# Router statistics ahead of the preceding routing, scores first in the last period, first weights rounded in two pieces

## The edit

In VectorE's program, the router statistics of batch p - 1 and their normalization stand at the end of period p, ahead of the routing of batch p - 2; before, they stood at the start of period p + 1. The last period has an order of its own on TensorE, ScalarE and VectorE: both groups of scores, the turns back of `h`, the ranks, then the turns back of the gated part, whose addition to x follows the routing. In `wide_blocks` the first weights are rounded in two pieces (those for the first product, those for the second), with the rows' copy between them, and `w_ready` counts pieces.

```diff
@@ -2118,7 +2118,7 @@
                     load_rows(n + 1, s + 1)
                 v = next_set(i, s)
                 if s % NB1 == 0 and v is not None:
-                    load_set(sp, A, env, 1, v, 0, w_loaded, lambda: sp.wait_ge(w_ready, v))
+                    load_set(sp, A, env, 1, v, 0, w_loaded, lambda: sp.wait_ge(w_ready, v * 2))
                 sp.wait_ge(ysb_done, 2 * n + 2 + 2)
                 sp.dma_start(dst[bass.ds(n * BLK, BLK), :].rearrange("(t p) d -> p t d", p=R), ysb[0:R, s % 2]
                              ).then_inc(y_stored[s % 2], 16)
@@ -2133,9 +2133,8 @@
 
                 for q, c in enumerate(PIECES):
                     pool.wait_ge(w_hi, 2 * (v - 1) + q + 1)
-                    i = pool.tensor_tensor(w_part[par][:, 1, c], staging[:, c], w_part[par][:, 0, c].bitcast(F32),
-                                           ALU.subtract)
-                i.then_inc(w_ready, 1)
+                    pool.tensor_tensor(w_part[par][:, 1, c], staging[:, c], w_part[par][:, 0, c].bitcast(F32),
+                                       ALU.subtract).then_inc(w_ready, 1)
 
             def body(n, i, s):
                 v = next_set(i, s)
@@ -2174,7 +2173,7 @@
             def opening(n, i, s):
 
                 if s % NB1 == 0:
-                    pe.wait_ge(w_ready, i * 2 + s // NB1 + 1)
+                    pe.wait_ge(w_ready, (i * 2 + s // NB1) * 2 + 1)
                 pe.wait_ge(hT_done, (n + 1) * KD)
                 gate(n, s, 0)
 
@@ -2189,6 +2188,8 @@
                 if not last(n):
                     transposes(n + 1, *after(i, s))
                 w = w_part[s // NB1 % 2]
+                if s % NB1 == 0:
+                    pe.wait_ge(w_ready, (i * 2 + s // NB1) * 2 + 2)
                 for j in range(KD):
                     pe.wait_ge(yT_done, n * KD + j + 1)
                     for k in range(FK):
@@ -2230,8 +2231,11 @@
             def round_a(n, f):
                 act.wait_ge(a_ready, n * FK + f + 1)
                 act.activation(aT[:, 0, f, :], gp[f % NA][:, 0:BLK], ACT.Copy).then_inc(a_hi, 1)
-            round_set0(act, env, 1)
-            copy_hT(0)
+            act.wait_ge(env["set0_loaded"], SET0_LOADED[1])
+            for q, c in enumerate(PIECES):
+                act.activation(w_part[0][:, 0, c], staging[:, c], ACT.Copy).then_inc(env["set0_hi"], 1)
+                if q == 0:
+                    copy_hT(0)
             silu(0, 0)
 
             def body(n, i, s):
@@ -2261,8 +2265,12 @@
                     dve.wait_ge(hT_hi, n * KD + j + 1)
                     dve.tensor_tensor(hT[:, 1, j, :], tp[j][:, 0:BLK], hT[:, 0, j, :].bitcast(F32), ALU.subtract
                                       ).then_inc(hT_done, 1)
-            rest_of_set0(dve, env, 1).then_inc(w_ready, 1)
-            rest_of_hT(0)
+            for q, c in enumerate(PIECES):
+                dve.wait_ge(env["set0_hi"], 1 + q + 1)
+                i = dve.tensor_tensor(w_part[0][:, 1, c], staging[:, c], w_part[0][:, 0, c].bitcast(F32), ALU.subtract)
+                i.then_inc(w_ready, 1)
+                if q == 0:
+                    rest_of_hT(0)
             added = iter(range(NT))
 
             def take(k):
@@ -2384,9 +2392,10 @@
         UB = TPB // 2
         PERIODS = range(BATCH + 2)
 
-        fills = [f for p in PERIODS for f in
+        fills = [f for p in PERIODS[:-1] for f in
                  [(k, q * UB + u) for u in range(UB) for k, q in (("h", p - 2), ("gated", p - 2), ("sum", p)) if 0 <= q < BATCH]
                  + ([("rec", (p - 1) * UB + u) for u in range(UB)] if 0 <= p - 1 < BATCH else [])]
+        fills += [(k, (BATCH - 1) * UB + u) for k in ("h", "gated") for u in range(UB)]
         fill_of = {f: i for i, f in enumerate(fills)}
 
         def wait_bank_free(pe, i):
@@ -2489,11 +2498,12 @@
                         i = pe.transpose(ltp[k][:, t * P:(t + 1) * P], xl[:, t, k * P:(k + 1) * P], ident[:, :])
                     i.then_inc(xl_used, 1)
 
-            def turn_back(gg, u):
+            def turn_back(gg, u, kinds=("h", "gated")):
 
                 if u == 0:
                     pe.wait_ge(lT_done, (gg + 1) * 2 * KD)
-                for kind, src in (("h", lT), ("gated", gT)):
+                for kind in kinds:
+                    src = {"h": lT, "gated": gT}[kind]
                     i = fill_of[kind, gg * TPG // 2 + u]
                     wait_bank_free(pe, i)
                     for t in range(2):
@@ -2517,6 +2527,7 @@
             def scores(gg):
 
                 b, g = divmod(gg, NGB)
+                pe.wait_ge(lT_done, (gg + 1) * 2 * KD)
                 if b > 0 and g == 0:
                     pe.wait_ge(lg_read, b)
                     pe.wait_ge(rk_read, b)
@@ -2562,6 +2573,15 @@
                 if p >= 2:
                     turn_xl(g0)
                     turn_xl(g0 + 1)
+                if p == BATCH + 1:
+                    scores(g0)
+                    scores(g0 + 1)
+                    for u in range(UB):
+                        turn_back(g0 + 2 * u // TPG, u % (TPG // 2), ("h",))
+                    ranks(p - 2)
+                    for u in range(UB):
+                        turn_back(g0 + 2 * u // TPG, u % (TPG // 2), ("gated",))
+                    continue
                 for u in range(UB):
                     g = g0 + 2 * u // TPG
                     if p >= 2:
@@ -2663,6 +2683,14 @@
                 if p < BATCH:
                     for t in range(TPG):
                         weigh(p, t)
+                if p == BATCH + 1:
+                    for g in range(NGB):
+                        norm_router(p - 2, g)
+                        copy_lT(p - 2, g)
+                    exponentials(p - 2)
+                    for u in range(UB):
+                        keep(p - 2, u)
+                    continue
                 if L:
                     norm_router(p - 2, 0)
                     copy_lT(p - 2, 0)
@@ -2902,11 +2930,8 @@
             n = counter()
             for k in range(KD):
                 coefficients(dve, env | dict(coef=coef), scratch, k, coef_step, n)
-            for p in PERIODS:
+            for p in PERIODS[:-1]:
                 C, R, L = p < BATCH, 0 <= p - 1 < BATCH, p >= 2
-                if L:
-                    router_stats(p - 2)
-                    norm_columns(p - 2, norm_L)
                 if R:
                     scan(p - 1)
                 for u in range(UB):
@@ -2927,8 +2952,14 @@
                     take_logits(p - 2)
                 if R:
                     add_recurrence(p - 1)
+                    router_stats(p - 1)
+                    norm_columns(p - 1, norm_L)
                 if L:
                     route(p - 2)
+            take_logits(BATCH - 1)
+            route(BATCH - 1)
+            for u in range(UB):
+                add_gated(BATCH - 1, u)
 
 
 def last_results(nc, env, out):
```

## The computation

```python
x = x + gb * ffn0(layernorm(x) * (1 + cb) + sb)     # combine two experts' results a token
h = layernorm(x) * (1 + ca) + sa
x = x + ga * recurrence(h)                          # per channel, scan over 1024 steps
h = layernorm(x) * (1 + cb) + sb
logits = h @ router_w.T                             # 8 experts
p, idx = top_k(softmax(logits), 2); p = p / sum(p)
rank = running count of an expert's tokens over all batches
keep = rank < capacity                              # 1281 slots an expert
buf[idx, rank] = h                                  # dispatch
out_buf = silu(buf @ w1) @ w2                       # experts, F = 1024
x = x + gb * (sum(p * out_buf[idx, rank] * keep) + h)
```

## The kernel as it stood

| | before |
|---|---|
| median of 3 runs | 2076.97 us (2073.08 to 2078.88) |
| profiled execution | 2075.51 us, span 2073.8 us |
| TensorE busy | 1621.7 us (78%) |
| VectorE busy | 1276.2 us (62%) |
| ScalarE busy | 884.3 us (43%) |
| GpSimd busy | 632.6 us (31%) |
| sends of tokens (L2445), all four batches | 65.0 us in 64 issues |

### Profiler output for the unedited kernel

The page is one execution under the profiler, slowest core; times in us unless marked ns, Lnnn a source line. Parts: engine busy times, 40 slices in busy tenths (PEclk is TensorE's granted clock), DMA queues, the critical chain, the costliest instruction groups (busy, mean ns, idle before and its releaser), DMA issues. The chain is left out here.

```text
span 2073.8 us, 26748 instructions
## 1 busy us (share of the span) xinstructions
PE 1621.7 (78%) x8992; PEld 1279.3 (62%) x8992; DVE 1276.2 (62%) x2584; ACT 884.3 (43%) x1533; POOL 632.6 (31%) x426
## 2 busy tenths in 40 slices
PE   5989897955999269999999635542399999999870
PEld 2434353513888268888888424432399999989870
DVE  4767676764675757777777489995234343343465
ACT  1675747561433135454444225432245343453320
POOL 4002020001144634333344456445211100111246
PEclk8989798986988679999999856765699999999985
DMA  8400000000011544444443411002213222122225
GB/s 293 178 1 2 1 0 0 1 1 30 1 41 41 188 137 152 150 138 140 139 148 117 148 54 54 28 34 72 93 37 91 75 92 75 41 85 75 77 71 165
DMA packets 116797, 169.27 MB, mean 82 GB/s; under 512 B 9960, under 2 KB 84584, under 8 KB 116592
## 3 DMA queue, kind: packets, MB, share of 16 engines
q1 hardware_dynamic: 104432, 134.75, 19.9%
q0 software_dynamic: 12288, 33.57, 5.0%
HBM read 106.10 MB, written 62.18 MB: 81 GB/s over the span
## 5 line engine op out<-in xcount | busy, mean ns | idle before, releaser
L2170 PE MATMUL ex_gp<-ex_hT,w_part 128*128 128x432 f32 x1152 | 249.4, 372 | 28.8 <-DVE ex_aT L2276 25.4
L2170 PEld LDWEIGHTS ex_gp<-ex_hT,w_part 128*128 128x128 f32 x1152 | 222.3, 196 | 44.4 <-DVE ex_aT L2276 31.3
L2199 PE MATMUL ex_yp<-ex_aT,w_part 128*128 128x432 f32 x1152 | 231.4, 360 | 0.0
L2228 ACT ACTIVATE ex_gp<-ex_gp 128x432 f32<-128x432 f32 x192 | 99.7, 519 | 297.8 <-PE ex_gp L2170 297.8
L2199 PEld LDWEIGHTS ex_yp<-ex_aT,w_part 128*128 128x128 f32 x1152 | 214.8, 188 | 8.7
L2276 DVE TENSOR_TENSOR ex_aT<-ex_gp,ex_aT 128x432 fp32r<-128x432 f32 x192 | 114.0, 606 | 134.9 <-ACT ex_aT L2232 134.9
L2136 POOL TENSOR_TENSOR w_part<-staging_all,w_part 128x2048 fp32r<-128x2048 f32 x14 | 63.8, 4580 | 377.4 <-ACT w_part L2224 377.4
L2031 DVE TENSOR_TENSOR ex_aT<-ex_a,ex_aT 128x512 fp32r<-128x512 f32 x92 | 160.2, 1741 | 2.3
L1969 PE MATMUL ex_dd<-ex_w_part,ex_aT 128*128 128x256 f32 x1104 | 143.5, 287 | 1.7
L1958 PE MATMUL ex_gp<-ex_hT,ex_w_part 128*128 128x512 f32 x552 | 142.1, 393 | 2.1 <-DVE ex_hT L2020 2.1
L1958 PE MATMUL ex_up<-ex_hT,ex_w_part 128*128 128x512 f32 x552 | 140.7, 391 | 0.0
(11 more groups left out here) (363 smaller groups left out, 3314.6 us busy)
## 6 DMA issues: line engine op xcount, KB each, us to landing
slots<-zero SPq DMA_DIRECT2D x70, 256.0 KB, 4.2
staging_all<-L_ffn_w SPq DMA_DIRECT2D x16, 1024.0 KB, 9.3
ex_rows<-slots SPq DMA_DIRECT2D x23, 512.0 KB, 4.0
y<-ex_ysb SPq DMA_DIRECT2D x23, 512.0 KB, 3.0
ex_rows<-slots SPq DMA_DIRECT2D x24, 432.0 KB
y<-ex_ysb SPq DMA_DIRECT2D x24, 432.0 KB
staging_all<-L_ffn_gate_w SPq DMA_DIRECT2D x12, 512.0 KB, 4.9
staging_all<-L_ffn_up_w SPq DMA_DIRECT2D x12, 512.0 KB, 5.9
```

The lines of the kernel that those rows point to most:

```text
L2170: mm = pe.matmul(gp[f % NA][:, 0:BLK], w_part[s // NB1 % 2][:, pw, c:c + P], hT[:, ph, k, :], start=k == 0 and q == 0, stop=k == KD - 1 an ...
L2199: mm = pe.matmul(yp[j][:, 0:BLK], w[:, pw, c:c + P], aT[:, pa, k, :], start=k == 0 and q == 0, stop=k == FK - 1 and q == 2)
L2228: act.activation(gp[f % NA][:, 0:BLK], gp[f % NA][:, 0:BLK], ACT.Silu).then_inc(a_ready, 1)
```

## Expected

The joined stage was taken as a chain through VectorE and GpSimd's sends: 9.5 us gained there, 5.4 lost in two periods, 1.6 gained by the pieces, about 5.7 in all; 2071.2 us, range 2065.5 to 2076.5.

## Timing with the edit

About level: a run takes 0.28% less time than it did.

The changed kernel took 2069.67 us (median of 20 runs, 2066.68 to 2077.03) against 2076.67 us of the kernel before on the same chip (20 runs, 2068.49 to 2081.97). The ratio is 0.9972, 95% interval 0.9963 to 0.9980. Forecast was 2071.2 us.

A forecast was written before the change was run, and what follows sets the result against it.

The forecast's parts named there:

- two likeliest outcomes: Whole kernel: within 0.3% of the time before, chance 0.49, and faster, chance 0.46; slower had 0.05.
- The main cause: End of the joined stage: statistics ahead of routing let GpSimd's 32 sends run without a break, about 9.5 us gained.
- The rank products in the way: TensorE, last batch: the previous batch's rank products stay ahead of its turns, so about 4 us come back.
- The loss in the earlier periods: Two periods: hT 6.4 us later, VectorE's product beside GpSimd's, 4.3 us more, statistics 1.5 shorter; net 2.7 each, 5.4 lost.
- The strongest bad case: Both periods: later hT delays the scans by its full 6.4 us beside the contention; about 7 us lost, 2084 us.
- The scores first: Last period: scores no longer wait behind the turns back, counted within the last routing's ending some 11.5 us earlier.
- The pieces: Start of the wide blocks: rounding in two pieces takes half off the path, first rows arrive late; 1.6 us gained.
- 4.3 less 1.5 us: Each of two periods: 4.3 us more for VectorE's product and scans, statistics 1.5 us shorter; net loss put at 2.7.

The follow-up runs named there:

- the second ten runs: The changed kernel run once more, unaltered, against the kernel before: 2071.21 us against 2075.03, ratio 0.9978.

## Afterwards

### Why the forecast held, and where it erred

The forecast of 2071.2 us (2065.5 to 2076.5) held 2069.67 us, and the ratio of 0.9972 lies at the edge between its two likeliest outcomes, within 0.3% and faster. The parts are measured inside the joined stage, between marks of the trace: VectorE's reading of the scores of batch 0, from where the stretch up to the sends counts; GpSimd's first send of batch 1, just behind the last recurrence; its last send of all. Batches count from 0. Where traces are compared at equal clock, that is TensorE's clock in the scores of batch 2, 3.42 us long at 1.2 GHz and 1.85 us at 2.4 GHz.

**The main cause.** The kernel is faster because the last batch's router statistics no longer wait for the routing of the batch before. It was forecast that the sends would gain about 9.5 us by it, GpSimd and no longer the routing setting the end. That is what happened: from the first send of batch 1 to the last send of all the changed kernel took 66.33 us and the kernel before 76.28 us, 9.95 us less. At equal clock, 1.2 GHz, a second trace of the changed kernel took 68.47 us, against 78.78 us in the kernel before with the rounding in pieces alone: 10.3 us less. With the statistics and the pieces changed but not the scores' order it was 70.43 us against 78.78 at that same clock: 8.3 us come from the statistics' place, and 2.0 us more from the scores' order on top. The scores' order alone gave 1.4 us (74.92 against 76.28). GpSimd's 32 sends now run from 1422.71 us without a gap, about 1.28 us apart; the last routing is ready at 1441.84 us, 1.3 us before its first send at 1443.14 us. The forecast's own rows would give 10.5 us (32 sends from 1416.4 us, the last beginning at 1456.1 instead of 1466.65 us); it took about 1 us off without saying why. In the trace 0.85 us lie between the end of a routing and its first send, which fills most of that.

**The rank products in the way.** About 4 us were forecast to come back because TensorE keeps the earlier batch's rank products (the matmuls that count tokens for each expert) ahead of the last batch's turns (the transposes of its normalized tiles). The tiles began at 1409.63 us, their turns at 1414.27 us; before, 0.74 us lay between the two. So 3.9 us.

**The loss in the earlier periods.** It was forecast at 5.4 us, in two periods: later rank products hold up the transposed input of the recurrence (`hT`), and VectorE's product of it then runs beside GpSimd's. The first send of batch 1 came 5.8 us later (103.94 us after the reading of batch 0's scores, against 98.17), and each of these steps was there. `hT` was complete 6.0 and 6.3 us later, just as the routing ended. VectorE's product and first scans took 11.1 us instead of 6.9. The product began 1.6 and 1.4 us earlier, the statistics being shorter. That is 2.6 and 2.9 us in the two periods, and 2.6 and 2.7 in the second trace of the change. With only the last batch's statistics moved, the first send came 4.5 us sooner than in the changed kernel (99.43 us) and the gain behind it stayed (66.41 us).

What the forecast did not see is that the delay of `hT` is only how the two products meet, and not what costs. With the recurrence's turns put ahead of the rank products `hT` was early and VectorE's product took 2.36 us again, yet the first send came no sooner (104.34 us): GpSimd's product of 4.66 us then ran beside the routing, and two operations on 64 elements a partition stood for 2.21 and 2.27 us instead of 0.22, until it ended. In the places traced here GpSimd's product costs VectorE about 4 us beside a product or the routing. In the kernel before it ran beside statistics with one input, which took 2.71 us as ever, and only one subtraction paid for it, 1.85 us long instead of 0.17. The change took the product from that shelter. The strongest bad case, 2084 us with the delay of `hT` added to this, did not come, since routing ended as `hT` did.

The Trainium skill (SBUF — State Buffer, SBUF: two separate sides) calls the port pair that VectorE and GpSimd share "an **exclusive lock**, not a bandwidth split", taken by a VectorE operation with two SBUF inputs against a GpSimd operation that reads SBUF. The trace agrees: an operation on 64 elements took 2.2 us, about as long as one GpSimd product of 128 x 1024 (two took 4.66 us), and the statistics with one input did not wait.

**The scores first: the size that was missed.** They were counted within 11.5 us by which the last routing would end earlier. It ended 9.9 us earlier, counted from the first send of batch 1 (45.78 us instead of 55.73). The forecast had no term for TensorE's clock. In the kernel before, turns back ran ahead of the scores, and the clock rose during them: groups of four took 1.06 and 0.97 us, then 0.60, and the scores twice 1.85 us at a granted clock of 1.00. With the scores at the front, their 32 matmuls took 6.83 us at 0.50, 3.1 us more. GpSimd was busy until 1442.8 us anyway, so this cost nothing here.

**The pieces.** Forecast 1.6 us; 1.4 in the first trace, and 1.7 with the pieces alone (7.52 us from rounding to first product instead of 9.21). The arrival of the first rows bounds it, as forecast.

**The rest, and luck.** Forecast 5.7 us, and 5.6 show in the trace up to the first product. So close a sum is partly luck: without any edit there, the stretch to the first send took 4.7 us longer in one trace, which ran one of two groups of scores of batches 1 and 2 each at 1.2 GHz (102.88 against 98.17). Two small sums of the forecast do not meet either: 4.3 less 1.5 us was put at 2.7, and the bad case counts 5.2 us where the sum has 5.4. The 7.0 us of the medians, and the 3.8 of the second ten runs, differ from 5.6 by what no part of the change explains. In the wide blocks nearly every third interval between blocks takes 23.0 or 24.5 us, in unlike places from trace to trace. In the changed kernel's trace, an interval of 24.5 us held 3 us at a granted clock of 0.50, and one of 23.0 us ran at 1.00 throughout. From the first product to the end the eight traces took 586.3 to 590.8 us. What decides that clock was not tried.

### What to carry to other kernels

Where an engine's program is in order, a small piece of work that another chain waits for belongs ahead of a long one that nobody needs yet, but only at the place where somebody waits: here the last batch gained 9.9 us, and without the same move for the earlier batches the kernel reached its first send of batch 1 4.5 us sooner and took 2064.66 us against 2077.49 before (ratio 0.9935, against 0.9972 with all moved). Before an operation is moved on VectorE, look what GpSimd runs beside the old and the new place; statistics with one input were here a shelter from its products, operations on two SBUF tensors were not. And measure such a stage between marks inside it, since a few microseconds of clock before and behind it hide a gain of this size.

### What was not expected of the hardware

- A VectorE operation on 64 elements a partition took 2.21 us instead of 0.22 us, where it fell beside a GpSimd product; statistics over 256 elements beside the same kind of product took no longer than alone (2.71 us for eight against 2.69).
- Where both engines had two products of 128 x 1024 to do at once, they took turns: VectorE's pair took 4.53 us where it began 0.04 us ahead of GpSimd's, and 6.58 us where GpSimd's began 0.14 us ahead; alone it took 2.35 us.
- The same code at the same place ran 16 small score matmuls in 1.85, 2.26 or 3.42 us, by TensorE's granted clock; the stretch of the stage behind it was 2.1 us longer in one trace of the changed kernel than in the other.
